# A vision tower's feed-forwards: hidden blocks in pairs, low-weight products of 64 features on half the rows

## What was changed

The blocks of `hidden` are taken two at a time. The product of low weights and the first 64 features no longer runs on all 128 rows and 512 columns (which also added low times low). It runs as two products on 64 rows and 256 columns each, `low_part(j, 0)` for the first 256 tokens on one half of the rows and `low_part(j, 1)` for the others on the other half; block 0's and block 1's stand next to each other on different row halves. For this the last transposes of `stack` write high and low parts to swapped row halves for the second 256 tokens. The second pair waits on a semaphore for the first. Both banks of a pair are closed at its end. The order of tasks moves with it: the stack of the second half now stands inside the third pair, the first output block follows four blocks instead of three, and the second follows six instead of five. ScalarE's and VectorE's copies of the stack move to other places between the blocks, and so do VectorE's sums and norms.

```diff
@@ -81,7 +81,7 @@
         return [(s, h, g) for g in range(PAIRS)]
 
     t = [("patch", u) for u in (0, 1)] + red("w1") + [("patch", u) for u in (2, 3)] + stack("xT", 0)
-    t += ff1("ff1", 0)[:5] + stack("xT", 1) + ff1("ff1", 0)[5:] + ff1("ff1", 1)[:1] + red("w2") + ff1("ff1", 1)[1:]
+    t += ff1("ff1", 0)[:4] + stack("xT", 1) + ff1("ff1", 0)[4:] + ff1("ff1", 1)[:2] + red("w2") + ff1("ff1", 1)[2:]
     t += ff2(0) + qkv(0)[:2] + [("mixA", i) for i in range(4)] + red("win")
     t += qkv(0)[2:4] + [("mixB", i) for i in range(3)] + [("mixC",)] + qkv(0)[4:]
 
@@ -104,8 +104,8 @@
     t += probabilities[:4] + turned(0) + probabilities[4:] + projected(0)
     t += context[:1] + red("x2_0") + context[1:] + turned(1) + projected(1)[:1] + stack("x2T", 0) + projected(1)[1:]
     first, second = ff1("ff1b", 0), ff1("ff1b", 1)
-    t += first[:2] + red("x2_1") + first[2:5] + stack("x2T", 1) + first[5:]
-    t += second[:3] + [("ff2b", 0)] + second[3:5] + [("ff2b", 1)] + second[5:]
+    t += first[:2] + red("x2_1") + first[2:4] + stack("x2T", 1) + first[4:]
+    t += second[:4] + [("ff2b", 0)] + second[4:] + [("ff2b", 1)]
 
     def raw(kind, h):
         return [(kind, h, c) for c in range(CHUNKS)]
@@ -121,7 +121,7 @@
     t += [("back", u) for u in range(DUOS)]
     first, second = ff1("ff1c", 0), ff1("ff1c", 1)
     t += stack("cT", 0) + first[:4] + stack("cT", 1) + first[4:]
-    t += second[:3] + [("ff2c", 0)] + second[3:5] + [("ff2c", 1)] + second[5:] + [("ff2c", 2), ("ff2c", 3), ("ff2c", 4)]
+    t += second[:4] + [("ff2c", 0)] + second[4:] + [("ff2c", 1)] + [("ff2c", 2), ("ff2c", 3), ("ff2c", 4)]
     return t
 
 
@@ -627,7 +627,7 @@
             def second_half(m):
                 if m in (1, 2):
                     first_input(m + 1)
-                if m == 4:
+                if m == 3:
                     stacked("xT", 1, alone=False)
                     act.wait_ge(s["wscale_ready"], 3)
 
@@ -676,7 +676,7 @@
             for h in range(HALVES):
                 act.wait_ge(s["x2scale_ready"], h + 1)
                 gelu("ff1b", h, cols_sb, pw[:, 24 + 6 * h:25 + 6 * h], pw[:, 21 + 6 * h:22 + 6 * h],
-                     between=lambda m: stacked("x2T", 1) if (h, m) == (0, 4) else None)
+                     between=lambda m: stacked("x2T", 1) if (h, m) == (0, 3) else None)
 
 
             def second_input(u):
@@ -805,7 +805,7 @@
                 third_input(u)
             for h in range(HALVES):
                 gelu("ff1c", h, b0_col, pm[:, 6:7], pm[:, 5:6],
-                     between=lambda m: third_stack(1) if (h, m) == (0, 2) else None)
+                     between=lambda m: third_stack(1) if (h, m) == (0, 3) else None)
 
         @block.vector
         def _(dve):
@@ -1218,15 +1218,10 @@
                 dve.wait_ge(s["xn_ready"], u + n)
                 return largest(col, slice(0, 128), xn[:, 2 * u:2 * u + 2 * n, :])
 
-            def first_half_out(m):
-                if m == 3:
-                    second_sum(0)
-                if m == 5:
-                    second_sum(1)
-                    norm(0, DUOS, "xn_ready")
-                    normal_maxima(58, 0, 1)
-
-            split_hidden(pw[:, 27:28], first_half_out)
+            split_hidden(pw[:, 27:28], lambda m: second_sum(0) if m == 5 else None)
+            second_sum(1)
+            norm(0, DUOS, "xn_ready")
+            normal_maxima(58, 0, 1)
             norm(1, DUOS, "xn_ready")
             low_input(0, 0)
             low_input(1, 0)
@@ -1443,7 +1438,7 @@
                                          scalar=pm[:, 9:10], in1=x1p[:, tiles, :], op0=ALU.mult,
                                          op1=ALU.add).then_inc(s["out_ready"], 1)
 
-            split_hidden(pm[:, 5:6], lambda m: third_stack(1) if m == 1 else None)
+            split_hidden(pm[:, 5:6], lambda m: third_stack(1) if m == 3 else None)
             split_hidden(pm[:, 5:6], lambda m: output(0) if m == 3 else None)
             for n in range(1, len(OUTPUTS)):
                 output(n)
@@ -1498,7 +1493,7 @@
                 bank = begin(stage, h, 1)[:, 0:HALF // 2].bitcast(F16)
                 for i in range(HT):
                     for z in range(2):
-                        ins = pe.transpose(bank[LOW * z:LOW * z + LOW, 128 * i:128 * i + 128],
+                        ins = pe.transpose(bank[group(z ^ (i // 2)), 128 * i:128 * i + 128],
                                            xs[:, HT * h + i, z, 0:LOW], eye16[:])
                 end(ins)
 
@@ -1526,16 +1521,34 @@
                 end(ins)
 
 
-            products = [(0, 0, 0), (1, 0, 0), (0, 1, 1), (1, 1, 1), (0, 1, 2)]
-
-            def hidden(stage, h, w, ms=range(FM)):
-                for m in ms:
-                    bank = begin(stage, h, m)
-                    for n, (z, c, k) in enumerate(products):
-                        ins = pe.matmul(bank[:, :], w[:, z, c, 128 * m:128 * m + 128], xt[:, k, half(h)],
-                                        start=n == 0, stop=n == len(products) - 1)
-                    end(ins)
-
+            products = [(0, 0, 0), (0, 1, 1), (1, 1, 1), (0, 1, 2)]
+            rests = [0]
+
+            def hidden(stage, h, w, ms=range(FM), between=lambda: None, ahead=0):
+
+                for m in ms[::2]:
+                    bank = [begin(stage, h, m + j, ahead=ahead + j) for j in range(2)]
+
+                    def full(j, first, last):
+                        for n, (z, c, k) in enumerate(products[first:last]):
+                            pe.matmul(bank[j][:, :], w[:, z, c, 128 * (m + j):128 * (m + j) + 128], xt[:, k, half(h)],
+                                      start=first + n == 0, stop=False)
+
+                    def low_part(j, r, stop=False):
+                        n = slice(HALF // 2 * r, HALF // 2 * (r + 1))
+                        return pe.matmul(bank[j][:, n], w[group(r), 1, 0, 128 * (m + j):128 * (m + j) + 128],
+                                         xt[group(r), 0, h * HALF + n.start:h * HALF + n.stop], start=False, stop=stop)
+
+                    full(0, 0, 4)
+                    full(1, 0, 2)
+                    between()
+                    low_part(0, 0).then_inc(s["rests_done"], 1)
+                    low_part(1, 1).then_inc(s["rests_done"], 1)
+                    full(1, 2, 4)
+                    rests[0] += 2
+                    pe.wait_ge(s["rests_done"], rests[0])
+                    end(low_part(0, 1, stop=True))
+                    end(low_part(1, 0, stop=True))
 
             pairs = [(0, 0), (1, 0), (0, 1)]
 
@@ -1697,15 +1710,18 @@
 
             pe.wait_ge(s["ff1w_ready"], 1)
             pe.wait_ge(s["xt_ready"], 2)
-            hidden("ff1", 0, ff1_hl, range(0, 5))
-            pe.wait_ge(s["xs1_ready"], 4)
-            stack("xT", 1, xs_a)
-            hidden("ff1", 0, ff1_hl, range(5, FM))
+            def other_half(name, signal, value, xs):
+
+                pe.wait_ge(s[signal], value)
+                stack(name, 1, xs)
+
+            hidden("ff1", 0, ff1_hl, range(0, 4))
+            hidden("ff1", 0, ff1_hl, range(4, FM), lambda: other_half("xT", "xs1_ready", 4, xs_a), ahead=2)
             pe.wait_ge(s["xt_ready"], 4)
             pe.wait_ge(s["xtb_ready"], 1)
-            hidden("ff1", 1, ff1_hl, range(0, 1))
+            hidden("ff1", 1, ff1_hl, range(0, 2))
             spread("w2")
-            hidden("ff1", 1, ff1_hl, range(1, FM))
+            hidden("ff1", 1, ff1_hl, range(2, FM))
             ff2_features(0, range(CHUNKS))
             pe.wait_ge(s["dma_qkv"], 64)
 
@@ -1811,16 +1827,13 @@
             pe.wait_ge(s["xt_ready"], 6)
             hidden("ff1b", 0, ff1_hl, range(0, 2))
             spread("x2_1")
-            hidden("ff1b", 0, ff1_hl, range(2, 5))
-            pe.wait_ge(s["xs2_ready"], 4)
-            stack("x2T", 1, xs_a)
-            hidden("ff1b", 0, ff1_hl, range(5, FM))
+            hidden("ff1b", 0, ff1_hl, range(2, 4))
+            hidden("ff1b", 0, ff1_hl, range(4, FM), lambda: other_half("x2T", "xs2_ready", 4, xs_a), ahead=2)
             pe.wait_ge(s["xt_ready"], 8)
-            hidden("ff1b", 1, ff1_hl, range(0, 3))
+            hidden("ff1b", 1, ff1_hl, range(0, 4))
             out_tokens("ff2b", 0, ff2_hl, 2 * FM)
-            hidden("ff1b", 1, ff1_hl, range(3, 5))
+            hidden("ff1b", 1, ff1_hl, range(4, FM))
             out_tokens("ff2b", 1, ff2_hl, 2 * FM)
-            hidden("ff1b", 1, ff1_hl, range(5, FM))
             out_tokens("ff2b", 2, ff2_hl, 2 * FM)
 
             terms = [(0, 0), (1, 1), (1, 2)]
@@ -1969,16 +1982,13 @@
             pe.wait_ge(s["xt_ready"], 9)
             pe.wait_ge(s["xtb_ready"], 2)
             hidden("ff1c", 0, fc_hl, range(0, 4))
-            pe.wait_ge(s["xs3_ready"], 8)
-            stack("cT", 1, xs_b)
-            hidden("ff1c", 0, fc_hl, range(4, FM))
+            hidden("ff1c", 0, fc_hl, range(4, FM), lambda: other_half("cT", "xs3_ready", 8, xs_b), ahead=2)
             pe.wait_ge(s["xt_ready"], 10)
```

(7 more changed lines are left out.)

## The computation

```python
def _L0_tok_ref(...):                       # D = 192, F = 768
    x = patches(input) @ patch_w + patch_b
    x = _layernorm(x, ln_g, ln_b) + _sinusoidal_pe(N, D)
    def ff(y):
        return jax.nn.gelu(y @ ff1_w + ff1_b) @ ff2_w + ff2_b
    identity = x
    x = ff(x)                               # stage "ff1"
    x = sparse_attn(x)
    x = x + identity
    identity = x
    x = ff(x)                               # stage "ff1b"
    return x + identity

def _L0_ffn_ref(...):
    h = jnp.einsum('bte,he->bth', x, w_fc * C0) + b0
    h = new_gelu(h)                         # stage "ff1c"
    return jnp.einsum('bth,eh->bte', h, w_proj * C1) + b1

h = _L0_tok_ref(...)
h = h + _L0_attn_ref(_layernorm(h), ...)
h = h + _L0_ffn_ref(_layernorm(h), ...)
```

## Baseline

| what | value |
| --- | --- |
| time, median of 3 runs | 249.24 us (247.4 to 249.48) |
| profiled execution, its own time | 247.65 us |
| its span | 245.9 us |
| granted TensorE clock, mean | 0.944 of full speed |
| TensorE busy (PE) | 209.9 us, 85% |
| VectorE busy (DVE) | 200.4 us, 81% |
| ScalarE busy (ACT) | 138.0 us, 56% |
| GpSimd busy (POOL) | 54.6 us, 22% |
| the chain that ended last | DVE 44%, PE 41%, ACT 5% |

### Its profile

How to read it: one execution, slowest core, us unless ns; L and a number is a source line. 1 busy time by engine, 2 the same in 40 slices (tenths; PEclk the granted TensorE clock), 3 DMA queues, 4 the chain that set the end, 5 groups by cost and what they waited for, 6 DMA issues and landing times.

```text
span 245.9 us, 4890 instructions
## 1 busy us (share of the span) xinstructions
PE 209.9 (85%) x1940; PEld 136.5 (56%) x1940; DVE 200.4 (81%) x450; ACT 138.0 (56%) x212; POOL 54.6 (22%) x86
## 2 busy tenths in 40 slices
PE   8799989899999899898999877896758603999995
PEld 4799434446565799663678544732325202444785
DVE  1298999998898975759979788999989886888963
ACT  4014687535237579137834467999947277139640
POOL 7011300060011031130011500907650101320800
PEclk9999999999999999999999979779999955599999
DMA  7999400300000000000000000000000000000012
GB/s 231 409 374 214 138 0 3 96 0 4 0 3 1 0 5 0 3 0 3 0 0 3 1 0 3 4 0 1 3 0 3 0 0 1 0 3 0 3 32 96
DMA packets 4586, 10.05 MB, mean 41 GB/s; under 512 B 633, under 2 KB 2233, under 8 KB 4564
## 3 DMA queue, kind: packets, MB, share of 16 engines
q1 hardware_dynamic: 4132, 9.28, 11.5%
q10 hardware_dynamic: 432, 0.47, 0.6%
HBM read 8.96 MB, written 0.79 MB: 40 GB/s over the span
## 4 chain that ended last, share of the span: by engine, by line
DVE 44%; PE 41%; ACT 5%; issue 4%; DMA 2%; POOL 1%; SPq 0%; DVEq 0%; POOLq 0%
PE bank L1535 9%; PE bank L1546 7%; DVE hh L917 3%; PE bank L1572 3%; DVE hh L1350 3%; PE bank L1481 3%; DVE amc L1283 3%; DVE rmax L1289 3%; DMA x_sb<-in_x 2%; DVE amc L1358 2%; DVE rsum L1321 2%; PE bank L1744 2%; DVE stats L841 2%; PE bank L1524 2%; PE bank L1634 2%
## 5 line engine op out<-in xcount | busy, mean ns | idle before, releaser
L1535 PE MATMUL bank<-xt,ff_hl 128*128 128x512 f16 x120 | 27.5, 379 | 0.8 <-issue 0.5
L556 ACT ACTIVATE pt<-bank,cols_sb,pw 128x512 f32<-128x512 f32 x24 | 18.0, 773 | 9.8 <-PE bank L1535 9.7
L1481 PE MATMUL bank<-ff_hl,eye 128*128 128x512 f16 x68 | 21.3, 461 | 0.0
L1535 PEld LDWEIGHTS bank<-xt,ff_hl 128*128 128x128 f16 x120 | 11.4, 98 | 14.3 <-ACT xt L532 1.0
L1598 PE MATMUL bank<-wp_sb,x_sb 128*128 128x192 f32 x96 | 16.9, 336 | 1.4 <-DMA x_sb<-in_x 1.4
L1598 PEld LDWEIGHTS bank<-wp_sb,x_sb 128*128 128x128 f32 x96 | 16.3, 198 | 2.2 <-DMA wp_sb<-in_patch_w 1.7
L917 DVE SCALAR_TENSOR_TENSOR hh<-pt,pw,hh 128x512 f16<-128x512 f32 x24 | 17.0, 747 | 0.4
L1514 PE MATMUL bank<-const_sb,amc 128*128 128x128 f32 x19 | 4.8, 307 | 12.9 <-DVE amc L1396 9.0
L441 POOL TENSOR_SCALAR var_eps<-mv 128x2 f32<-128x2 f32 x12 | 3.0, 254 | 54.9 <-DVE mv L844 54.9
L1535 PE MATMUL bank<-xt,fc_hl 128*128 128x512 f16 x60 | 13.6, 379 | 0.2 <-ACT xt L800 0.2
L602 ACT ACTIVATE x_sb<-x_sb 128x512 f32<-128x512 f32 x12 | 7.0, 632 | 10.5 <-DVE x_sb L1045 10.5
(11 more groups left out here) (281 smaller groups left out, 530.9 us busy)
## 6 DMA issues: line engine op xcount, KB each, us to landing
x_sb<-in_x SPq DMA_DIRECT2D x7, 384.0 KB, 8.4
wide_in<-in_ff_w SPq DMA_DIRECT2D x1, 768.0 KB, 8.9
wide_in<-in_w_fc SPq DMA_DIRECT2D x1, 768.0 KB, 4.3
wp_sb<-in_patch_w SPq DMA_DIRECT2D x2, 288.0 KB, 4.4
wide_out<-in_ff_w SPq DMA_DIRECT2D x1, 576.0 KB, 11.6
win_sb<-in_w_in SPq DMA_DIRECT2D x1, 576.0 KB, 15.2
wide_out<-in_w_proj SPq DMA_DIRECT2D x1, 576.0 KB, 3.8
out<-xr SPq DMA_DIRECT2D x3, 192.0 KB, 2.0
```

The costliest lines, as they stand in the source:

```text
L556: act.activation(g32[:, n % PAIRS, :], bank[:, :], ACT.Gelu_apprx_tanh, bias=bias[:, m:m + 1], scale=scale).then_inc(s["g_ready"], 1)
L1481: pe.matmul(banks[(at[0] + ahead) % BANKS][:, :], eye16[:], w2, start=True, stop=True)
L1535: ins = pe.matmul(bank[:, :], w[:, z, c, 128 * m:128 * m + 128], xt[:, k, half(h)], start=n == 0, stop=n == len(products) - 1)
```

## A guess before measuring

VectorE was taken to bound the first feed-forward stage, TensorE's hidden and output products the second and third. Terms of -0.2, 0 and +0.2 us gave no change: 249.2 us, between 247.2 and 251.3, within 1% at 0.68.

## Timing with the edit

New time over old: 1.0199, so slower.

The changed kernel took 252.77 us (median of 6 runs, 251.9 to 255.12) beside 249.36 us for the kernel before (median of 6). The ratio is 1.0199, with a 95% interval of 1.0153 to 1.0245: slower for certain, and by about 2%. It is formed from undisturbed runs alone, as some runs of one kernel take some per cent longer at a lower granted clock, and it is not the quotient of the two medians. The profiled execution took 252.98 us, its span is 251.2 us, 5.3 us more than before; the granted TensorE clock is nearly the same (0.946, before 0.944), and 1.00 in the three feed-forward stages of both traces.

What follows compares the result with a forecast made beforehand.

Steps and rivals of the forecast that it cites:

- Two hidden blocks would take about 2.0 us of TensorE instead of 2.16: All feed-forward stages: eight full products plus two half-row pairs replace ten full products, 0.17 us less per two blocks.
- the ratio of two float32 rows: Hidden products: 0.68 us against 1.10 in float32, scaled to float16, makes each half-row pair about 0.13 us instead of 0.216.
- the order was to come to zero: Second stage: VectorE's sums start later, but a low half that stood among them comes before; net about zero.
- 0.6 was forecast: Second stage: VectorE's sums start some 0.6 us later, by one block (1.08 us) more less about 0.5 of saving.
- 0.75 was forecast: Second stage: one low half of 0.75 us, which stood among VectorE's sums, now comes before them.
- the second half would start 0.7 us later: Third stage: ScalarE's stack copy moves behind the fourth GELU, so TensorE starts the second half's products 0.7 us later.
- three cheaper pairs of blocks give back 0.5: Third stage, second half: three pairs of blocks save 0.5 us of TensorE, leaving the stage at +0.2.
- In the first stage 0.2 us would be won: First stage: waits stay with VectorE between hidden blocks, so cheaper products give little, -0.2 us.
- The slower side: Half-row pairs: no overlap in float16, semaphore wait drains about 0.15 us in each of 18 pairs; about 252 us.

## Review

### Why the prediction of no change was wrong

The kernel became 2.0% slower (1.53% to 2.45%), where no change was forecast, at 249.2 us. In the traces 5.0 of the 5.3 us lie in the three feed-forward stages, and undoing the parts in the changed kernel, each on top of the one before, splits them:

| part of the change | measured by | us |
| --- | --- | --- |
| low products in row halves | low products put back on all rows | 2.17 |
| VectorE's first sum of the second stage at the step of the sixth block | put back at the fourth | 1.33 |
| the copies of the third stage's stack after the fourth block | put back | 0.96 |
| what is left of pairing and order | difference from before (0.11, 0.80 and -0.37 in the three stages) | 0.54 |

**The main cause is twofold: the passage between full and half rows (2.2 us) and the order that the pairing brought (2.8 us).** With full products, VectorE's sum and the third stage's copies put back, the paired kernel is as fast as the old one within the interval (248.97 us, ratio 0.9979, 0.9928 to 1.0029).

1. *Two hidden blocks would take about 2.0 us of TensorE instead of 2.16.* This step failed, in size and in sign: they take 2.37 us. The two half-row products do run side by side, 0.28 us from start to end for both, and still hold TensorE for 0.32 us, for about 0.108 us of columns (half of a full product's 0.216). Full products stream until 119.27 us; the half rows' weights are loaded only at 119.37, and the next full product starts at 119.59. One product on 64 rows of the old kernel, without partner or semaphore, makes a block 1.29 us long instead of 1.08. So about 0.21 us is paid for stepping to half rows and back, with one product there or with two. Twice per two blocks that is 0.43 us, and the halves save 0.22. The Trainium skill says in "TensorEngine Tiling (Array Packing)", Key Properties, that changing the tiling mode, unlike changing the tile, drains the engine; the trace agrees, with loads that begin 0.10 us after the last full column in 33 of the changed kernel's 36 pairs of half-row products (the other three follow the transposes of an input). The Trainium skill says in "TensorE: Matmul & The Clock Gate", "Part 3: Packing small matmuls — row/col tiling", that products on different row groups start some 4 ns apart; the trace agrees, with starts 3 to 4 ns apart in all 36.

2. *How the estimate went astray.* It took the ratio of two float32 rows of the kernel before (0.68 us for a half-row pair, 1.10 for full rows) and scaled it. A ratio treats a fixed cost as proportional. Read as a half plus a constant, the same rows give 0.55 + 0.13 us; an estimate for float16 is then 0.108 + 0.13 = 0.24 us per pair, 0.48 for two, more than the 0.43 that they replace. But these lengths overlap (54.13 and 0.68 reach to 54.81, and the next row starts at 54.73). From start to start the half rows take 0.60 us and the full rows 1.04 (the next half rows start at 55.77), which gives a constant of 0.08 us and would still leave a gain of 0.06 us for two blocks. So these rows warned against the ratio, but the 0.21 us could not be had from them.

3. *In the second stage, the order was to come to zero.* It cost 2.1 us (33.85 before, 35.98 with low products on all rows). What was missed is where VectorE's first sum stands in its program. The prediction asked only when the second output block ends. The sum had moved behind the low half of the fifth block, whose GELU waits for the last pair to close; VectorE stood idle for 3.3 us beside a finished output block. Put back, it returned 1.33 us. The other 0.80 us are a sum of the kind that the prediction made, with other sizes: the second sum starts 1.46 us later in the stage, where 0.6 was forecast. Of these, 1.08 are the one hidden block more ahead of its output block, with no saving against them, and 0.4 the last low half, which waits for a GELU and a high half of the pair. The low half that no longer stands among the sums and norms gives back 0.66 (0.75 was forecast).

4. *In the third stage, the second half would start 0.7 us later, and three cheaper pairs of blocks give back 0.5.* The first part held: the start moved from 7.6 to 8.35 us after the stage's first product, by the wait for ScalarE's later copy, with row halves or without, and putting the copies back returned 0.96 us. The second part failed with the first step: the three pairs cost 0.64 us.

5. *In the first stage 0.2 us would be won.* It lost 0.62 us, of which 0.52 came back with full products. That VectorE hides TensorE there is right for plain extra work: with one product of each block on 64 rows in the old kernel, 0.21 us more in each of the 12 blocks, the stage took 21.73 us against 21.74. The paired kernel loses there because VectorE's low part of an input waits for ScalarE's high part, which stands behind the GELU of the third block, and that block is now closed with the fourth: VectorE's wait was 0.75 us with the row halves and 0.21 us with full products.

6. *The slower side.* It was named as 252 us, by a drain of 0.15 us per two blocks at the wait between the half-row pairs, and row halves that do not overlap. That the time came near this is luck, as the way is another: the halves overlap, the semaphore costs nothing where two full products stand before its wait, and what is paid is the passage (0.43 us per two blocks) and the order.

### What to carry to other kernels

Packing two small products side by side pays only if their columns are long beside the passage to another row shape: here 0.21 us per passage against 0.108 us saved. Leave such products on full rows, or group them, though no run here shows that a group pays the passage once. A cost per switch has to be taken from rows as a constant and not as a ratio. When a change moves an output in one engine's order, its consumers' places in the programs of the others must be gone through one by one: a statement two blocks later cost 1.3 us of the chain, and a copy behind one more high half and GELU nearly 1 us.

### What the runs showed of the hardware that was not expected

- A product of 512 columns on 64 rows between products on 128 rows costs more than on 128: the block grew from 1.08 to 1.29 us.
- The weight load of a half-row product was not hidden by full products ahead of it: it began 0.10 us after their last column. The load of the full product behind began 0.21 us after the start of two half-row products of 256 columns, and 0.32 us after that of one of 512: about 0.10 us after their columns, too.
- With the two half-row pairs adjacent and a semaphore wait between them, the second starts 0.37 us after the first (118.96 to 119.33), though one lasts 0.28 us: about 0.09 us from the recorded end of a product to the load that waited for it.
